# A mixture-of-experts kernel: the second experts' weights split two stages earlier, gathered ready into two buffers

### Which function is being tuned?

```python
def _L1_gnn_ref(x, w, edge_index):
    src, dst = (edge_index[0], edge_index[1])
    msgs = x[src]
    summed = jax.ops.segment_sum(msgs, dst, num_segments=x.shape[0])
    deg = jax.ops.segment_sum(jnp.ones_like(dst, dtype=x.dtype), dst, num_segments=x.shape[0])
    neighbor_mean = summed / jnp.maximum(deg, 1.0)[:, None]
    message = jnp.concatenate([x, neighbor_mean], axis=-1)
    weighted = jnp.einsum('of,nf->no', w, message)
    return jax.nn.relu(weighted)

def _L1_ffn_ref(x, gate_w, gate_b, sw1, sb1, sw2, sb2, rw1, rb1, rw2, rb2):
    hs = jax.nn.gelu(jnp.einsum('td,nfd->ntf', t, sw1) + sb1[:, None, :], approximate=False)
    shared = jnp.einsum('ntf,ndf->td', hs, sw2) + sb2.sum(axis=0)
    logits = t @ gate_w.T + gate_b
    probs = jax.nn.softmax(logits, axis=-1)
    top_v, top_i = jax.lax.top_k(probs, K)
    cw = jnp.zeros_like(probs).at[jnp.arange(T)[:, None], top_i].add(top_v)
    hr = jax.nn.gelu(jnp.einsum('td,efd->etf', t, rw1) + rb1[:, None, :], approximate=False)
    oe = jnp.einsum('etf,edf->etd', hr, rw2) + rb2[:, None, :]
    routed = jnp.einsum('etd,te->td', oe, cw)
    return (shared + routed).reshape(b, s, d)
```

### What was edited?

1. `neighbour_mean` also reads the second experts' weights, one matrix of one expert in each of its 16 tiles, splits them on ScalarE and VectorE, and stores both halves to DRAM, with the biases as tails of the rows. The adjacency's load of a later tile is issued ahead of these stores.
2. `split_experts` replaces `experts` for the second experts: weights are gathered already split, with their biases, straight into the operands' buffers. There are two buffers, used by tiles in turn, and a load is left out where the tile two before had the same expert. Everything is unrolled.
3. `combine` adds no bias any more (each expert's output has it), takes the places' columns directly as gather indices, and has eight buffers instead of four.
4. In the second routing the splits of the first weights and the table of gates by expert are gone. The first experts have one output buffer instead of two.

```diff
@@ neighbour_mean
+            load(0)
+            load(1)
+            load_later(0)
+            load_later(1)
+            sp.dma_start(G.bw1_dram[:, 2 * 1024:], w["B_b1"]).then_inc(S.tails_out, 16)
+            for e in range(EXPERTS):
+                sp.dma_start(G.bw2_dram[e * P:(e + 1) * P, 2 * 1024:], w["B_b2"][e].partition_broadcast(P)
+                             ).then_inc(S.tails_out, 16)
+            for t in range(NT):
+                if t + 2 < NT:
+                    load(t + 2)
+                sp.wait_ge(S.later_lo, t + 1 + BASE)
+                for i, half in enumerate((later_h, later_l)):
+                    sp.dma_start(split[t // EXPERTS][t % EXPERTS, :, i * 1024:(i + 1) * 1024],
+                                 half[:, t % 2].bitcast(F32)).then_inc((S.later_out0, S.later_out1)[t % 2], 16)
+                if t + 2 < NT:
+                    load_later(t + 2)
+            sp.wait_ge(S.later_out0, 16 * NT + BASE)
+            sp.wait_ge(S.later_out1, 16 * NT + BASE)
...
+            def split_later(t, u):
+                act.wait_ge((S.later_in0, S.later_in1)[u], (t - u) * 8 + 16 + BASE)
+                act.wait_ge((S.later_out0, S.later_out1)[u], (t - u) * 16 + BASE)
+                act.activation(later_h[:, u], later[:, u], ACT.Copy).then_inc(S.later_hi, 1)
...
+                dve.wait_ge(S.later_hi, t + 1 + BASE)
+                dve.tensor_tensor(later_l[:, u], later[:, u], later_h[:, u], ALU.subtract).then_inc(S.later_lo, 1)
@@ route
-                sl.did(dve.memset(same[:, 0:1], 0.0))
-                sl.do(dve.tensor_tensor(same[:, 1:NST], bg.bucket[:, 1:NST], bg.bucket[:, 0:NST - 1], ALU.is_equal))
+                lag = 2 if shared else 1
+                sl.did(dve.memset(same[:, 0:lag], 0.0))
+                sl.do(dve.tensor_tensor(same[:, lag:NST], bg.bucket[:, lag:NST], bg.bucket[:, 0:NST - lag],
+                                        ALU.is_equal))
@@ split_experts (new)
+            def rows(g):
+                if g < NST:
+                    pool.wait_ge(S.t_done, g - 1 + BASE)
+                    for j in range(2):
+                        gather(E.xs[:, g % 2, j], G.hn_dram, G.tok[:, 2 * g + j:2 * g + j + 1], xs_in[g % 2])
+
+            def first_weights(g):
+                if g < NST:
+                    if g >= 2:
+                        pool.wait_ge(S.hid_done, (g - 1) * FC + BASE)
+                        pool.wait_ge(S.gelu_done, (g - 1) * FC + BASE)
+                    gather(E.w1[g % 2][:, :].bitcast(F32), G.bw1_dram, G.wnew[:, g:g + 1], w1_in[g % 2], **bound)
+
+            def second_weights(g):
+                if g < NST:
+                    if g >= 2:
+                        pool.wait_ge(S.y_ready, (g - 1) * 2 + BASE)
+                    gather(E.w2[g % 2][:, :].bitcast(F32), G.bw2_dram, G.wnew[:, g:g + 1], w2_in[g % 2], **bound)
+            first_weights(1)
+            second_weights(1)
+            rows(2)
+            rows(3)
+            first_weights(2)
+            for g in range(NST - 2):
+                rows(g + 4)
+                first_weights(g + 3)
+                second_weights(g + 2)
...
+            transposes(0)
+            transposes(1)
+            hidden(0)
+            for g in range(NST):
+                if g + 2 < NST:
+                    transposes(g + 2)
+                if g + 1 < NST:
+                    hidden(g + 1)
+                outputs(g)
@@ combine
-    RING = 4
+    RING = 8
...
-                gate(pool, S.x_ready, x_done(t - RING), S.passed)
-                pool.tensor_copy(place[:, u], G.place[:, :].rearrange("p (k t) -> p t k", k=TOPK)[
-                    :, bass.ds(t, 1), :].rearrange("p a k -> p (a k)")).then_inc(S.place_ready, 1)
-                gate(pool, S.place_ready, done(t), S.passed)
...
+            for t in range(NT):
+                if t >= RING:
+                    pool.wait_ge(x_ready, t - RING + 1 + BASE)
+                for k in range(TOPK):
+                    pool.indirect_dma_start(
+                        out=y[:, t % RING, k], out_offset=None, in_=G.ys_dram,
+                        in_offset=bass.IndirectOffsetOnAxis(ap=G.place[:, k * NT + t:k * NT + t + 1], axis=0)
+                        ).then_inc(y_in[t % RING], 16)
```

More of the change, by code:

```diff
@@ L56 @@
 SLOTS = NST * SLOT_TILE
+W1ROW = 2 * 1024 + 2
+WROW = 2 * 1024 + D
 class Step:
@@ L1416, in _ @@
                     pool.wait_ge(S.h_ready, t + 1 + BASE)
[L1417 to L1424, removed]
+                    pool.tensor_tensor(G.X[:, t], G.X[:, t], brow[0], ALU.add).then_inc(S.x_biased, 1)
+            pool.wait_ge(S.slotted, 6 + BASE)
+            if shared:
+                for dst, table, sem in ((E.w1, G.bw1_dram, S.sw_w1_first), (E.w2, G.bw2_dram, S.sw_w2_first)):
+                    pool.indirect_dma_start(out=dst[0][:, :].bitcast(F32), out_offset=None, in_=table,
+                                            in_offset=bass.IndirectOffsetOnAxis(ap=G.wnew[:, 0:1], axis=0)
+                                            ).then_inc(sem, 16)
+            else:
+                row = bass.IndirectOffsetOnAxis(ap=G.wrow[:, 0:1], axis=0)
+                pool.indirect_dma_start(out=E.w1[:, :, :].rearrange("p c f -> p (c f)"), out_offset=None,
+                                        in_=w[pre + "W1"], in_offset=row).then_inc(S.sw_w1_first, 16)
+                pool.indirect_dma_start(out=E.w2[:, :], out_offset=None, in_=w[pre + "W2"],
+                                        in_offset=row).then_inc(S.sw_w2_first, 16)
             pool.wait_ge(S.tok_ready, 1 + BASE)
@@ L1513, in count @@
                 dve.tensor_reduce(bs.count[:, :], onehot[:, :, :], AX.X, ALU.add).then_inc(bs.counted, 1)
[L1515 to L1520, removed]
             sl = Step(dve, S.slotted, 0, 9)
@@ L1613, in _ @@
                 shared_sum(7)
-            rest_first()
+            else:
+                rest_first()
         @block.scalar
@@ L1661, in _ @@
             if shared:
+                act.wait_ge(S.srow_ready, 1 + BASE)
                 for b in range(NB):
                     shared_hidden(b)
-            act.wait_ge(S.sw_w1_first, 16)
-            for c in range(DC):
-                act.activation(E.w1h[:, c], E.w1[:, c], ACT.Copy).then_inc(S.first_hi, 1)
+            else:
+                act.wait_ge(S.sw_w1_first, 16)
+                for c in range(DC):
+                    act.activation(E.w1h[:, c], E.w1[:, c], ACT.Copy).then_inc(S.first_hi, 1)
         @block.tensor
@@ L1769, in __init__, with experts @@
         self.xs = sb("xs", [P, 2, 2, D])
-def experts(nc, G, w, pre, E, biased):
+def experts(nc, G, w, pre, E):
     F, w1, w2, w1h, w1l, xs = E.F, E.w1, E.w2, E.w1h, E.w1l, E.xs
@@ L1830, in _ @@
                     load_w2(g - 1)
[L1831 to L1834, removed]
+                if g >= 2:
+                    pool.wait_ge(S.y_ready, done(g - 2, 2) + BASE)
+                gather(b2[:, u], w[pre + "b2"], G.owner[:, g:g + 1], b2_in[u])
             load_w2(NST - 1)
@@ L1840, in store @@
                 sp.wait_ge(S.y_ready, done(g, 2) + BASE)
-                sp.dma_start(ys_dram[:, bass.ds(g, 1), :, :].rearrange("p a j d -> p (a j) d"),
-                             y[:, u]).then_inc(stored[u], 16)
-            loop(sp, NST, store)
+                sp.dma_start(ys_dram[:, g], y[:, :, :]).then_inc(stored[u], 16)
+            for g in range(NST):
+                store(g, g % 2)
             for u in range(2):
@@ L1991, in _, with combine @@
             loop(pe, NST, body, peel=2)
-def combine(nc, G, w, out):
-    RING = 4
+def combine(nc, G, out):
+    RING = 8
     with Phase(nc, "combineB_") as ph:
[L1999 to L2002, removed]
         y = ph.sb("y", [P, RING, TOPK, D])
[L2004 to L2010, removed]
-        block = ph.block()
-        def x_done(t):
-            return t + 1 + RING
+        y_in = ph.sems("sw_y_in0", "sw_y_in1", "sw_y_in2", "sw_y_in3", "sw_y_in4", "sw_y_in5", "sw_y_in6", "sw_y_in7")
+        x_first, x_ready, stored = ph.sems("x_first", "x_ready", "stored")
+        block = ph.block()
+        @block.gpsimd
+        def _(pool):
+            for t in range(NT):
[6 more added lines that the diff above has]
+                        ).then_inc(y_in[t % RING], 16)
+        @block.vector
+        def _(dve):
+            for t in range(NT):
+                dve.wait_ge(y_in[t % RING], 32 * (t // RING + 1))
+                dve.scalar_tensor_tensor(out=G.X[:, t], in0=y[:, t % RING, 0], scalar=G.gate[:, t, 0:1], in1=G.X[:, t],
+                                         op0=ALU.mult, op1=ALU.add).then_inc(x_first, 1)
+                dve.wait_ge(x_first, t + 1 + BASE)
+                dve.scalar_tensor_tensor(out=G.X[:, t], in0=y[:, t % RING, 1], scalar=G.gate[:, t, 1:2], in1=G.X[:, t],
+                                         op0=ALU.mult, op1=ALU.add).then_inc(x_ready, 1)
@@ L2017, in _ @@
         @block.sync
         def _(sp):
```

(194 more changed lines are left out.)

55 lines of the change are left out of this document (13 added, 42 removed).

### Where does the old version spend its time?

One profiled execution on the slowest core, in us unless ns is written; L12 is line 12 of the kernel. 1 busy time (PEld: TensorE's weight loads), 2 busy tenths in 40 slices (PEclk: granted clock), 3 DMA queues, 4 the chain that ended last, 5 costly groups with the idle time before them and its releaser, 6 DMA issues. The chain is left out here.

```text
span 2684.8 us, 42304 instructions
## 1 busy us (share of the span) xinstructions
PE 2286.9 (85%) x14187; PEld 1872.3 (70%) x14187; DVE 1624.4 (61%) x2728; ACT 1142.0 (43%) x2516; POOL 1011.0 (38%) x1124
## 2 busy tenths in 40 slices
PE   5699896989879639999999959898998896897885
PEld 4698785555558438999999747787896575586771
DVE  6544483999978346666666465665212485545765
ACT  3211213999964226666666412111323221424650
POOL 0677776777762022322233141000000064305655
PEclk9799897999989869999999979899899898898995
DMA  7211554122124122314144142211200111213646
GB/s 245 82 52 36 178 188 171 49 67 71 46 91 161 69 94 94 130 57 175 50 153 153 40 159 68 59 49 31 76 25 4 61 32 30 81 32 118 193 135 196
DMA packets 110426, 255.25 MB, mean 95 GB/s; under 512 B 36856, under 2 KB 41720, under 8 KB 107712
## 3 DMA queue, kind: packets, MB, share of 16 engines
q1 hardware_dynamic: 72768, 160.60, 17.5%
q0 software_dynamic: 37232, 90.62, 10.9%
q10 hardware_dynamic: 272, 2.10, 0.2%
HBM read 248.06 MB, written 83.82 MB: 124 GB/s over the span
## 5 line engine op out<-in xcount | busy, mean ns | idle before, releaser
L2922 POOL DMA_INDIRECT rec_dram<-rec,rec_place x256 | 272.1, 1063 | 88.5 <-issue 82.5
L1966 PE MATMUL expertsA__psH<-expertsA__xh,expertsA__w1h 128*128 128x256 f32 x736 | 208.4, 283 | 9.5 <-DVE expertsA__w1l L1906 7.1
L1966 PE MATMUL expertsA__psH<-expertsA__xh,expertsA__w1l 128*128 128x256 f32 x736 | 207.4, 282 | 0.0
L1966 PE MATMUL expertsA__psH<-expertsA__xl,expertsA__w1h 128*128 128x256 f32 x736 | 207.3, 282 | 0.0
L839 DVE TENSOR_SCALAR graph_cols<-graph_number,graph_rec 128x512 f16<-128x512 f16 x384 | 194.3, 545 | 0.0
L894 PE MATMUL graph_psA<-graph_cols,graph_row 128*128 128x512 f16 x384 | 116.2, 384 | 57.3 <-DVE graph_cols L839 57.3
L1978 PE MATMUL expertsA__psY<-expertsA__w2h,expertsA__hh 128*128 128x512 f32 x368 | 148.1, 403 | 5.9 <-issue 5.9
L1966 PEld LDWEIGHTS expertsA__psH<-expertsA__xh,expertsA__w1h 128*128 128x128 f32 x736 | 140.2, 191 | 11.1 <-issue 7.3
L1978 PE MATMUL expertsA__psY<-expertsA__w2h,expertsA__hl 128*128 128x512 f32 x368 | 146.0, 397 | 0.0
L1978 PE MATMUL expertsA__psY<-expertsA__w2l,expertsA__hh 128*128 128x512 f32 x368 | 146.0, 397 | 0.0
L1864 ACT ACTIVATE expertsA__w2h<-expertsA__w 128x1024 fp32r<-128x1024 f32 x92 | 89.8, 1048 | 125.0 <-PE expertsA__psY L1978 125.0
(11 more groups left out here) (650 smaller groups left out, 7099.2 us busy)
## 6 DMA issues: line engine op xcount, KB each, us to landing
ys_dram<-expertsA__y SPq DMA_DIRECT2D x23, 512.0 KB, 2.9
ys_dram<-expertsB__y SPq DMA_DIRECT2D x23, 512.0 KB, 2.9
adj_dram<-graph_adj SPq DMA_DIRECT2D x16, 512.0 KB, 5.4
nmean_adj<-adj_dram SPq DMA_DIRECT2D x16, 512.0 KB, 3.6
av_dram<-aproj_av SPq DMA_DIRECT2D x8, 528.0 KB, 3.1
attn_v<-av_dram SPq DMA_DIRECT2D x8, 528.0 KB, 4.2
sort_owner<-key_dram SPq DMA_DIRECT2D x2, 2048.0 KB, 17.6
X<-in_x SPq DMA_DIRECT2D x1, 4096.0 KB, 33.3
```

What stands on the lines that cost most here:

```text
L1966: mm = pe.matmul(psH[(u * FC + f) % RING][:, 0:BLK], a[:, c, n], b[:, c], start=(c + k == 0), stop=(c == DC - 1 and k == 2))
L2922: pool.indirect_dma_start(out=G.rec_dram, out_offset=bass.IndirectOffsetOnAxis(ap=G.rec_place[:, j:j + 1], axis=0), in_=G.rec[:, j], in_of ...
```

### How long did it take before?

| what | us |
|---|---|
| time, median of 3 runs | 2680.94 (2680.63 to 2685.64) |
| the profiled execution's own time | 2686.56 |
| its span in the profile | 2684.8 |
| TensorE busy | 2286.9 |
| VectorE busy | 1624.4 |
| ScalarE busy | 1142.0 |
| GpSimd busy | 1011.0 |
| first and last matmul of the neighbour sums | 1687.0, 1867.6 |
| first matmul of the second experts' hidden units, last copy of their outputs | 2427.18, 2618.36 |
| first and last gather of the last stage | 2625.2, 2676.7 |

### Did it help?

The kernel now needs 0.9% less time.

| | before | after |
|---|---|---|
| time, median of 4 runs each | 2683.29 us | 2659.50 us |
| lowest to highest | 2680.63 to 2688.57 | 2658.40 to 2668.80 |
| span of the profiled execution | 2684.8 | 2667.0 |

The ratio is 0.991, with a 95% interval of 0.9893 to 0.9927: the kernel became 23.8 us faster.

The account below looks back on a forecast made before the run. The prediction took the DMA queues to bound most of the second experts' stage after the change, which TensorE with gaps bound before. Sum: 2681 - 10 - 10 + 6 - 1 = 2666 us, range 2643 to 2680.

Parts of the forecast that it names:

- 10 us for the experts' stage: Second experts: taking the weight splits away gains 10 us, not 30, because the DMA queues then bound most of the stage.
- at most 30 us could be won there: Second experts: 23 tiles at about 8 us each, with a floor of about 6.7 us a tile, leave at most 30 us.
- its ceiling at 344 GB/s: Second experts' DMA: 54 to 58 MB at the store queue's 344 GB/s take 157 to 169 us.
- wide loads bind where experts change: Second experts: 13 to 15 loads of 2.36 MB, 31 to 35 MB, crowded into the tiles where experts change.
- The strongest way to slower: Second experts: loads don't hide in two buffers, experts take 20 us more than before, 2696 us; slower was given 0.09.
- The last stage: 10 us: Last stage: without waits for copied indices a gather takes 0.96 us, 8 us less; with an earlier start, 10 in all.
- The DMA leaves room: Last stage: the DMA share of 0.62 at 196 GB/s leaves room for the faster gathers.
- The neighbour sums: 6 us more: Neighbour sums: added splits and 24 MB fit beside TensorE's work; only the last subtraction and two stores add 6 us.
- The split of the first weights: 1 us less: Ahead of the experts: dropping the split of the first weights gives back 1 us.

### Why was the prediction right in its direction and too small in its size?

**The main cause.** The kernel is 23.8 us faster because the second experts' stage no longer splits weights between their arrival and the matmuls, and TensorE's gaps there close: the stage took 195.6 us before and 173.2 after. A tile took some 8.0 us before and takes 6.5 after wherever no full load comes with it. That it is the splits is shown by the kernel before with the splits left out, and with them the waits of loads and TensorE for them: its stage took 158.4 us and the whole 35.9 us less than before, in the old order of work. The new order without loads took 158.6 us, so it gave nothing beyond that. The second buffers are not tested: they keep a load from waiting for the matmuls, a wait that the kernel without splits doesn't have either.

**The step that failed: 10 us for the experts' stage.** The prediction said that at most 30 us could be won there and that the DMA would take back 20. The measured gain is 22 us. Both numbers were off. What could be won was 37 us: I took the stage as 23 tiles of 8 us that would fall to 6.7. The 8 us were right, but a tile fell to 6.5, and the way from the first transpose to the first output, which I left out, became 4.7 us shorter without the splits. And the DMA takes back 15 us, not 20, and holds up nine of the 22 steps from tile to tile, not most of the stage. I had set its ceiling at 344 GB/s, from a queue that was busy 16.8% of the time. With the weights loaded for every tile the queues moved about 420 GB/s for most of the stage. By 344 GB/s that kernel's 74.7 MB would have needed 217 us; its stage took 192.8.

**The mechanism that held: wide loads bind where experts change.** The number of loads was expected at 13 to 15 (13 in the stage) and the bytes at 54 to 58 MB (53.4). That they cost time is shown by the changed kernel without them, 17.4 us less in all and 15 in the stage. That it is the bytes of one tile, not the number of gathers, is shown by loads of half the width: even with one for each tile the stage took 158.1 us. A full load with the tile's rows and store is 3.41 MB, 8.1 us at 420 GB/s against 6.5 us of TensorE. In the trace nine steps from tile to tile take 7.5 to 9.4 us in place of 6.5, 16 us together, and the stage is 15 us longer than without loads; the rest of the 13 loads hide. The strongest way to slower, loads that don't hide in the two buffers and make the experts 20 us slower than before, did not come: even with a full load for every tile the stage took 192.8 us, under the 195.6 of before.

The Trainium skill, DMA: Bandwidth & Descriptors, section Where 436 GB/s comes from, puts the ceiling of the 16 ports at 435 GB/s; the 420 here lie just below it. The same section of the Trainium skill lets about 358 GB/s bind transfers between HBM and SBUF; here the measurement decides against that. In the Trainium skill, DMA: Bandwidth & Descriptors, section Bandwidth, 425 GB/s are reported for a 16 MB load by one core alone; one core runs here too, and its 420 agree with that.

**The last stage: 10 us, and 8.8 measured** (7.3 in it and 1.5 ahead of it). The size was right, the reason only in part, and luck helped. I put the 13.0 us of waits of the gathers down to the copied indices, took 8 us off for them, and left out the 4.6 us that the copies themselves hold GpSimd; the gathers in turn became 4.3 us longer (35.1 us for 30.8), which I had not foreseen, and the two nearly cancel. From the first gather to the last it was 51.5 us before and is 43.6. With the copies and the four buffers put back alone the kernel took 2660.15 us, which can't be told from 2659.5; in its trace the gathers took 46.3 us from first to last. So putting the copies and the four buffers back returns 2.7 us of the 7.9. What gave the rest, the registers and gates around the copies, the bias or something else of that stage, is open. "The DMA leaves room" was too bold as well: its share went from 0.62 to 0.72, and the median landing of a gather from 3.7 to 4.8 us.

**The neighbour sums: 6 us more, and 5.0 measured.** TensorE stayed at 150.00 of 150 us with the splits and some 21 MB more of traffic beside it in that window, and the next stage waits for the last subtraction and its two stores. All six traces with this stage changed show 195.9 to 196.2 us from its first matmul to the next stage, the two with the old one 190.9 and 191.1.

**The split of the first weights: 1 us less was expected**, and nothing can be seen: 144.6 and 144.8 us from the second routing to the experts.

The sum of the terms was -15 us for a measured -23.8, and nearly all of the difference is the experts' term; the range of 2643 to 2680 us held the time.

### What carries over to other kernels?

Take a stage's floor from the work of its busiest engine, and its length between landmarks, not from a window in its middle: the window here hid a fifth of what could be won, 30 us for 37. When work before a matmul is moved to an earlier stage, its price comes back as bytes; compare, tile by tile, the bytes that one tile brings with the time that TensorE needs for it, since buffers of two tiles don't average over a run of heavy ones. Count bytes and not loads: 22 loads, nearly all of half width, were free where 13 whole ones cost 15 us. (The half loads bring only part of what the matmuls need, so they measure a price and are no design.)

### What did the runs show of the hardware that was not expected?

- The rate of a queue worked out from a small busy share is no ceiling: 11.55 MB in 16.8% of 200 us are 344 GB/s, while the same 16 engines moved 400 to 430 GB/s in most slices when they were kept full, with rows of 8 and 10 KB among rows of 2 KB.
- A gather can be held up on GpSimd by an addition of VectorE. In the last stage before, all 32 gathers took 0.95 to 1.00 us; after, 13 of them took 1.09 to 1.46 us, and each of these began while an addition of VectorE that reads the gathered rows had run for 0.13 to 0.49 us. Whenever it began, such a gather ended 1.58 to 1.59 us after the start of that addition, as here:

```profile
2619.57 0.75 DVE L2017 SCALAR_TENSOR_TENSOR X<-combineB__y,B_gate,X 128x512 f32<-128x512 f32 x1 [9.44 <-DMA combineB__y<-ys_dram,B_place]
2619.80 1.36 POOL L2008 DMA_INDIRECT combineB__y<-ys_dram,B_place  x1 [0.30 <-issue]
...
2638.08 0.75 DVE L2017 SCALAR_TENSOR_TENSOR X<-combineB__y,B_gate,X 128x512 f32<-128x512 f32 x1 [2.75 <-DMA combineB__y<-ys_dram,B_place]
2638.21 1.45 POOL L2008 DMA_INDIRECT combineB__y<-ys_dram,B_place  x1 [0.30 <-issue]
```

  The load on the DMA doesn't explain it: with a full load for every tile, at a DMA share of 1.00 in the middle of the experts' stage, the gathers of rows took 0.95 to 0.98 us.
- Code that no edit touched, from the end of the neighbour sums to the second routing, took between 397.8 and 404.7 us in the eight traces, so a difference of 5 us in one trace says nothing unless it is placed in a stage. TensorE's granted clock in that stretch was 0.89 or 0.90 in the four traces of 403.4 to 404.7 us and 0.91 or 0.92 in the four of 397.8 to 400.1.
